# The tail of a recurrence layer as a pipeline of its own: statistics one block ahead, more PSUM banks, a third buffer for rows

## What was changed

The tail of the last pair gets code of its own. On TensorE the statistics of block b+1 stand ahead of the output products of block b. The statistics and the products use separate banks: statistics those of the recurrence's fractions, products a ring of four. A third buffer for `h` rows is laid over `ratio`, a second set of `spread` rows over `own`. Rows of block b+3 are asked for once the products of block b are made, ahead of the store of block b. Nothing of the tail stands between the last units but the square of block 0 on ScalarE and, behind the last fractions, its statistics on TensorE.

```diff
         def final_bank(i, b, n):
 
-            return final_ps[:, (5 * (i * STEPS + b) + n) % 3, :]
+            if i < pairs - 1:
+                return final_ps[:, (5 * b + n) % 3, :]
+            if n < 2:
+                return (frac_ps if b else final_ps)[:, n, :]
+            m = (3 * b + n - 2) % 4
+            return job_ps[:, m, :] if m < 3 else final_ps[:, 2, :]
+
+        def h_rows(i, b):
+            if i < pairs - 1:
+                return h_again[:, b % 2, :, :]
+            if b % 3 < 2:
+                return h_again[:, b % 3, :, :]
+            return ratio[:, :, :, :].rearrange("p u w n -> p (u w n)")[:, 0:TILES * T].rearrange("p (t n) -> p t n", t=TILES)
...
+        def spread_rows(i, b):
+            return own[:, :, 0, 0:T] if i == pairs - 1 and b % 2 else spread[:, :, :]
...
@@ sync: load_h @@
-                if b >= 2:
+                if i < pairs - 1 and b >= 2:
 
                     sp.wait_ge(out_made, i * BLOCKS + 3 * (b - 1))
-                sp.dma_start(h_again[:, b % 2, :, :], out_rows[order[i], :, :, piece(b)]).then_inc(h_again_in[b % 2], 16)
+                elif b >= 3:
+
+                    sp.wait_ge(out_made, i * BLOCKS + 3 * (b - 2))
+                elif b == 2:
+
+                    sp.wait_ge(folded, pairs * folds(UNITS))
+                sp.dma_start(h_rows(i, b), out_rows[order[i], :, :, piece(b)]).then_inc(h_in(i, b)[0], 16)
...
             def last_traffic(i):
 
-                for b in range(2):
+                for b in range(3):
                     load_h(i, b)
                     load_x_again(i, b)
                 for b in range(STEPS):
+                    if b + 3 < STEPS:
+                        load_h(i, b + 3)
+                        load_x_again(i, b + 3)
                     store_result(i, b)
-                    if b + 2 < STEPS:
-                        load_h(i, b + 2)
-                        load_x_again(i, b + 2)
                     if b < STEPS // 2:
...
@@ scalar @@
+            def tail(i):
+
+                mean_square(i, 0)
+                square(i, 1)
+                logarithm(i, 0)
+                other_deviations(i, 0)
+                for b in range(1, STEPS):
+                    mean_square(i, b)
+                    if b + 1 < STEPS:
+                        square(i, b + 1)
+                    logarithm(i, b)
+                    other_deviations(i, b)
...
-                    if i == pairs - 1 and v >= EARLY:
-                        final(i, v - EARLY)
+                    if i == pairs - 1 and v == UNITS - 2:
+                        square(i, 0)
...
@@ tensor @@
-                    if i == pairs - 1 and v >= EARLY:
-                        final(i, v - EARLY)
+                    if i == pairs - 1 and v == UNITS - 1:
+                        statistic(i, 0, 0)
+                        statistic(i, 0, 1)
...
-            for step in range(UNITS - EARLY, FINAL_UNITS):
-                final(pairs - 1, step)
+            last = pairs - 1
+            for b in range(STEPS):
+                if b + 1 < STEPS:
+                    statistic(last, b + 1, 0)
+                    if b == 0:
+                        ends(last, 0)
+                    statistic(last, b + 1, 1)
+                if b:
+                    ends(last, b)
+                middle(last, b)
...
@@ vector @@
-            for step in range(UNITS - EARLY, FINAL_UNITS):
-                final(pairs - 1, step)
+            last = pairs - 1
+            variance(last, 0)
+            for b in range(STEPS):
+                if b + 1 < STEPS:
+                    variance(last, b + 1)
+                for n in range(TILES):
+                    final_result(last, b, n)
```

More of the change, by code:

```diff
@@ L1309, in wkv_layer @@
         MIDDLE = 1
-        mean_sq = spread[:, 2, :]
         wk, wv, wr, wo = (sb(n, [P, 7, P]) for n in ("wk", "wv", "wr", "wo"))
@@ L1336, in wkv_layer @@
         h_again_in = [sem("h_again_in0"), sem("h_again_in1")]
+        last_h_in = [sem(f"last_h_in{n}") for n in range(3)]
         x_again_in, stored = [sem("x_again_in0"), sem("x_again_in1")], sem("stored")
+        last_x_in = [sem(f"last_x_in{n}") for n in range(3)]
         def piece(b):
@@ L1342, in final_bank, with h_in, x_in_at @@
         def final_bank(i, b, n):
-            return final_ps[:, (5 * (i * STEPS + b) + n) % 3, :]
+            if i < pairs - 1:
[10 more added lines that the diff above has]
+            return ratio[:, :, :, :].rearrange("p u w n -> p (u w n)")[:, 0:TILES * T].rearrange("p (t n) -> p t n", t=TILES)
+        def h_in(i, b):
+            return (h_again_in[b % 2], (b // 2 + 1) * 16) if i < pairs - 1 else \
+                (last_h_in[b % 3], (b // 3 + 1) * 16)
+        def x_in_at(i, b):
+            return (x_again_in[b % 2], (b // 2 + 1) * 16) if i < pairs - 1 else \
+                (last_x_in[b % 3], (b // 3 + 1) * 16)
+        def spread_rows(i, b):
+            return own[:, :, 0, 0:T] if i == pairs - 1 and b % 2 else spread[:, :, :]
         def x_at(i, b):
@@ L1388, in load_x_again @@
                     sp.wait_ge(out_seen, (i * STEPS + b) * TILES)
-                sp.dma_start(x_at(i, b), rows[order[i], :, :, piece(b)]).then_inc(x_again_in[b % 2], 16)
+                sp.dma_start(x_at(i, b), rows[order[i], :, :, piece(b)]).then_inc(x_in_at(i, b)[0], 16)
             def store_result(i, b):
@@ L1506, in store_h, with square, mean_square, deviation @@
                 act.dma_start(out_rows[order[i], :, t, c * T:(c + 1) * T], h[:, n, :]).then_inc(h_stored[n], 16)
+            def square(i, b):
+                act.wait_ge(*h_in(i, b))
+                act.wait_ge(stats_made, i * STEPS + b)
+                act.activation(squares[:, :, :], h_rows(i, b), ACT.Square).then_inc(squared, 1)
+            def mean_square(i, b):
+                act.wait_ge(stats_made, i * STEPS + b + 1)
+                act.wait_ge(scaled, i * BLOCKS + (b if i < pairs - 1 else max(b - 1, 0)) * TILES)
+                act.activation(spread_rows(i, b)[:, 2, :], final_bank(i, b, 0), ACT.Square).then_inc(squared, 1)
+            def deviation(i, b, image):
+                rows = spread_rows(i, b)
+                for half in (slice(0, 64), slice(64, 128)):
+                    ins = act.activation(rows[half, 2 * image, :], rows[64 * image:64 * image + 64, MIDDLE, :], ACT.Exp, scale=-0.5)
+                ins.then_inc(rs_ready, 1)
+            def logarithm(i, b):
+                rows = spread_rows(i, b)[:, MIDDLE, :]
+                act.wait_ge(var_ready, i * 2 * STEPS + 2 * b + 2)
+                act.activation(rows, rows, ACT.Ln).then_inc(rs_ready, 1)
+                act.wait_ge(rs_ready, i * 4 * STEPS + 4 * b + 1)
+                deviation(i, b, 0)
+            def other_deviations(i, b):
+                rows = spread_rows(i, b)[:, MIDDLE, :]
+                deviation(i, b, 1)
+                act.wait_ge(rs_ready, i * 4 * STEPS + 4 * b + 3)
+                act.activation(rows, rows, ACT.Exp, scale=-0.5).then_inc(rs_ready, 1)
             def final(i, v):
                 b, f = divmod(v, FRAME)
[L1511 to L1515, removed]
                 if f == 0 and b > 0:
-                    deviation(b - 1, 1)
-                    act.wait_ge(rs_ready, i * 4 * STEPS + 4 * (b - 1) + 3)
-                    act.activation(spread[:, MIDDLE, :], spread[:, MIDDLE, :], ACT.Exp, scale=-0.5).then_inc(rs_ready, 1)
+                    other_deviations(i, b - 1)
                 elif b == STEPS:
@@ L1523, in final @@
                 elif f == 1:
-                    act.wait_ge(h_again_in[b % 2], (i * STEPS // 2 + b // 2 + 1) * 16)
-                    act.wait_ge(stats_made, i * STEPS + b)
-                    act.activation(squares[:, :, :], h_again[:, b % 2, :, :], ACT.Square).then_inc(squared, 1)
+                    square(i, b)
                 elif f == 3:
-                    act.wait_ge(stats_made, i * STEPS + b + 1)
-                    act.wait_ge(scaled, i * BLOCKS + b * TILES)
-                    act.activation(mean_sq, final_bank(i, b, 0), ACT.Square).then_inc(squared, 1)
+                    mean_square(i, b)
                 elif f == 4:
[L1534 to L1537, removed]
+                    logarithm(i, b)
[5 more added lines that the diff above has]
+                for b in range(1, STEPS):
+                    mean_square(i, b)
+                    if b + 1 < STEPS:
+                        square(i, b + 1)
+                    logarithm(i, b)
+                    other_deviations(i, b)
             def recurrence(i, before):
@@ L1572, in _ @@
                     recurrence(i + 1, i)
-            for step in range(UNITS + 2 - EARLY, FINAL_UNITS):
-                final(pairs - 1, step)
+            tail(pairs - 1)
         @block.tensor
@@ L1619, in ends @@
             def ends(i, b):
[L1621 to L1624, removed]
+                rows = h_rows(i, b)
+                last = i == pairs - 1
+                if last:
```

(46 more changed lines are left out.)

## What the kernel has to compute

```python
x_bi = 0.5 * (x_fwd + x_bwd)
h = jax.nn.sigmoid(r) * x_bi
mu = jnp.mean(h, axis=-1, keepdims=True)
var = jnp.var(h, axis=-1, keepdims=True)
h = (h - mu) * jax.lax.rsqrt(var + LN_EPS) * ln_g + ln_b
out = jnp.einsum('btc,dc->btd', h, Wo)
return jnp.transpose(out, (0, 2, 1)).reshape(B, C, H, W)
...
x = x + _L2_conv_ref(_gn(x), L2_conv_Wk, L2_conv_Wv, L2_conv_Wr, L2_conv_Wo, ...)
```

## Where the time went without the edit

| | |
|---|---|
| time, median of 3 runs | 2579.18 us (2579.17 to 2581.6) |
| time of the profiled execution | 2578.78 us, its span 2577.0 us on core 1 |
| spans of the 8 cores | 2560.2 to 2577.0 us |
| busy, whole span | PE 84%, DVE 79%, ACT 64% |
| recurrence layer, start of the last pair's first statistics | 2162.67 us |
| stores of its blocks issued at | 2184.52, 2194.20, 2208.52, 2219.15, 2233.01, 2242.69, 2255.82 us; the last waits for a result of 2265.5 |
| first transfer of the next layer | 2269.93 us |

### Profiler output for the unedited kernel

One profiled execution on the slowest core, in us unless ns is written; L12 is line 12 of the kernel. 1 busy time (PEld: TensorE's weight loads), 2 busy tenths in 40 slices (PEclk: granted clock), 3 DMA queues, 4 the chain that ended last, 5 costly groups with the idle time before them and its releaser, 6 DMA issues. The chain is left out here.

```text
span 2577.0 us, 64453 instructions; the slowest of 8 cores (2560.2 to 2577.0 us)
## 1 busy us (share of the span) xinstructions
PE 2160.0 (84%) x26828; PEld 1492.9 (58%) x26828; DVE 2027.6 (79%) x4439; ACT 1645.1 (64%) x2505; POOL 399.9 (16%) x915
## 2 busy tenths in 40 slices
PE   3899999999999999766766588988999988866766
PEld 2799999999999965456644332333332332256644
DVE  5999989999898735655576599999999998664565
ACT  4999999999999812125523376776776776424523
POOL 2444444444444300000000000000000000000000
PEclk9999999999999989978778799999999999988768
DMA  8777767777777543173042200104112214762042
GB/s 277 241 236 241 239 234 238 237 237 237 236 240 236 173 140 131 62 214 99 35 138 74 76 9 25 53 13 135 37 65 78 83 48 166 246 202 100 15 158 99
DMA packets 112114, 373.71 MB, mean 145 GB/s; under 512 B 10064, under 2 KB 23120, under 8 KB 107856
## 3 DMA queue, kind: packets, MB, share of 16 engines
q1 hardware_dynamic: 104912, 357.01, 42.0%
q10 hardware_dynamic: 6912, 12.59, 1.3%
HBM read 306.21 MB, written 63.36 MB: 143 GB/s over the span
## 5 line engine op out<-in xcount | busy, mean ns | idle before, releaser
L274 ACT ACTIVATE stat_patches<-stat_patches,stat_shift,stat_rstd 128x384 f32<-128x384 f32 x1024 | 638.0, 695 | 82.6 <-POOL stat_shift L260 81.9
L413 DVE BATCH_NORM_STATS2 stat_raw<-stat_patches 64x6 f32<-64x384 f32 x1024 | 489.3, 535 | 23.4 <-DMA stat_patches<-patches 23.3
L303 PE MATMUL stat_conv_ps<-stat_patches,held 128*64 128x64 f32 x12288 | 414.3, 224 | 8.4 <-ACT stat_patches L274 5.0
L303 PEld LDWEIGHTS stat_conv_ps<-stat_patches,held 128*64 128x64 f32 x12288 | 384.6, 139 | 13.9 <-ACT stat_patches L274 5.9
L320 PE MATMUL stat_gram_ps<-stat_y 128*128 128x129 f32 x2048 | 296.7, 287 | 0.0
L320 PEld LDWEIGHTS stat_gram_ps<-stat_y 128*128 128x128 f32 x2048 | 247.8, 191 | 17.5 <-issue 0.2
L280 ACT ACTIVATE stat_y<-stat_conv_ps 128x384 f32<-128x384 f32 x256 | 217.5, 850 | 4.1 <-PE stat_conv_ps L303 3.9
L447 DVE COPY stat_y<-stat_conv_ps 128x384 f32<-128x384 f32 x256 | 210.9, 824 | 7.3 <-PE stat_conv_ps L303 7.3
L1775 DVE TENSOR_TENSOR_SCAN wkv_past<-wkv_own,wkv_past,wkv_gap 128x512 f32<-128x512 f32 x168 | 214.8, 1278 | 0.0
L258 POOL TENSOR_TENSOR stat_rstd<-stat_var,stat_half 128x8 f32<-128x8 f32 x128 | 212.9, 1663 | 10.7
L1677 PE MATMUL wkv_frac_ps<-wkv_past,wkv_past_diag 128*128 128x512 f32 x288 | 166.0, 660 | 57.3 <-DVE wkv_past L1775 57.1
(11 more groups left out here) (278 smaller groups left out, 4191.9 us busy)
## 6 DMA issues: line engine op xcount, KB each, us to landing
stat_patches<-patches SPq DMA_DIRECT2D x256, 768.0 KB, 4.5
held<-after SPq DMA_DIRECT2D x20, 768.0 KB, 9.2
held<-after SPq DMA_DIRECT2D x5, 3072.0 KB, 15.1
f_again<-after SPq DMA_DIRECT2D x16, 768.0 KB, 5.4
after<-wkv_h ACTq DMA_DIRECT2D x48, 256.0 KB, 2.0
wkv_h_again<-after SPq DMA_DIRECT2D x16, 768.0 KB, 7.0
held<-L_toeplitz SPq DMA_DIRECT2D x1, 6144.0 KB, 23.6
held<-x SPq DMA_DIRECT2D x3, 2048.0 KB, 16.9
```

Source lines behind the costliest of these rows:

```text
L274: ins = act.activation(at, at, ACT.Relu, bias=shift[:, n // 2 % 2, k:k + 1], scale=rstd[:, n // 2 % 2, k:k + 1])
L303: ins = pe.matmul(conv_ps[64 * image:64 * image + 64, b % BANKS, PATCHES * c:PATCHES * (c + 1)], toeplitz[:, CHUNK * (s % CHUNKS) + GROUP ...
L413: ins = dve.bn_stats(raw[:, s % 2, image * JOBS + g, :], patches[0:64, s % BUFFERS, image, GROUP * g:GROUP * (g + 1), :].rearrange("p c n ...
```

## Timing with the edit

The edit hardly moved the run time (-0.44%).

The changed kernel takes 2568.84 us at the median of 6 runs against 2579.18, a ratio of 0.9956 with a 95% interval of [0.9938, 0.9975]: 0.44% faster, about 11 us by the ratio and 10 by the medians. The interval is 6 to 16 us.

What follows compares the result with a forecast made beforehand. The last 105 us of the recurrence layer bind, with TensorE, h-row loads and a ScalarE-VectorE chain taking turns. Ending at 2249.7 against 2266.2 saves 16.5 us; less 2 to 3 of new waits, 2565.5 us, between 2560.5 and 2571.5.

Steps and rivals of the forecast that it cites:

- TensorE should run through: Tail blocks: 4.2 us first statistics, seven blocks of about 9.4, then 5.3 of outputs, ending at 2245.
- The recurrence ends about 5 us earlier: End of recurrence: first-row wait (4.08 us) and squaring (1.49) on ACT move behind the exponentials; first statistics near 2170.
- I count 2 to 3 us of new waits: Tail loads: one period of 9.3 us from request to use, against up to 10.65 taken; 2 to 3 us lost.
- no lost clock: TensorE in the tail: moves from late starts to continuous work, so no clock loss was expected.
- The last results: End of the tail: the last three results add about 4.5 us on DVE, ending at 2249.7 against 2266.2 before.
- The way to the other side: Tail rival: queued loads land late, blocks stay at 13 us, late first outputs add 3: 2582 us; chance of slower 0.02.

## Looking back

### Why the prediction was right, and where its sum was off

**The outcome.** Forecast were 2565.5 us, 13.7 less than before, and 2560.5 to 2571.5 as the range. Measured were 2568.84 us, about 10 less; the ratio's interval is 6 to 16 us less. The direction and the range held. By the time alone the forecast of 13.7 cannot be told from what was measured. By the stretch, from the request of the hand-over rows near the end of the recurrence to the next layer, the saving was over-estimated: 14.0 us forecast, 8.5 measured, in one execution. That the number came this close is in part luck, for the sum gave weight to parts that bring nothing or cost, and put the clock at nothing.

**The main cause** is that the rows of `h` are asked for with a longer lead, so TensorE no longer stands still for them. In the kernel before, it waited 9.3 us a core behind the recurrence and ran for a while at the lower clock: 81.5 us from the end of the recurrence to the last product, of which it was busy for 70.2. Given the third buffer and the earlier requests and nothing else, the kernel before waited 0.15 us and was busy for 66.3 at full clock, and the stretch from the hand-over request to the next layer fell from 120.8 to 107.7 us; the whole change reached 112.3. A third buffer with the old, late requests gave 106.8, early requests with the old two buffers 109.2. By the stretch each of these alone is better than the whole change. By the times they cannot be told from it: the ratio to before is 0.9947 with buffer and requests together, 0.9969 with the early requests alone and 0.9956 with the whole change, and the intervals overlap; the third buffer with late requests has too few executions for one.

**"With statistics one block ahead, banks of their own and loads asked for once the products are made, TensorE should run through."** With all three it did not quite: it waited 4.1 us a core. Of the three it is the sooner loads that carry the gain, with the third buffer, which this step did not name. The statistics ahead are what keeps TensorE from running through. With the whole change kept and only the statistics put back in their place, blocks lasted TensorE 9.17 us, no core waited for rows and the stretch was 108.7 us. The forecast counted the order as a part of the gain. It brings none: statistics one block ahead read their rows one block sooner, which spends the lead that the third buffer had bought. In an undisturbed block rows are used 9.0 us after their request with the statistics ahead and 18.2 us with them in place; with them ahead TensorE waited on every core. The price of 3.6 us in the stretch (112.3 against 108.7) is from one execution of each kernel, and the times do not separate the two (ratios to before of 0.9956 and 0.9938).

**"The recurrence ends about 5 us earlier", as ScalarE no longer waits for the first rows there.** Right, at 4.3 us: the last gating, which ends the recurrence, came 26.0 us after the hand-over request instead of 30.3. But work moved with it: behind the last gating TensorE has 202 matmuls instead of 188, 4.6 us more at full clock. The kernel before with only these steps moved later shows what that is worth alone: ratio 0.9999 [0.9988, 1.001]. The time moves behind the recurrence; it does not go away.

**"I count 2 to 3 us of new waits", taken back from the gain.** This is the term that was mis-sized, together with "no lost clock". The sum's run through without waits comes to about 71 us from last gating to last product, and 70.9 was measured with the four hand-over loads left out. With them the changed kernel took 76.9, so waits and clock cost 6.0 us: 4.1 of waiting, and 1.9 because TensorE's same 202 matmuls took 72.8 us instead of 70.9, at a granted clock of 0.96 to 1.00 instead of 1.00. I had compared a lead of 9.3 us with landings of at most 10.65, seen in the kernel before. In the changed kernel one load on core 0 took 13.4 us to land; without the hand-over loads the two loads into the same buffer took 5.9. The last results also took 5.8 us behind the last product, not 4.5.

**The base.** The sum was made on core 1 of the profiled execution, the slowest, whose stretch was 124.6 us where the mean core had 120.8. For the changed kernel it comes to 110.6 us (last result 2249.7, plus 3.7 to the next layer, plus 2.5 of waits, less the request at 2145.3), and 112.3 was measured in the mean. So of the 5.5 us by which the saving in the stretch was too large (14.0 against 8.5), 3.8 lie in the base and 1.7 in the terms. A look at the other seven cores before would have shown the larger part. The slowest core need not have the longest tail: in the changed kernel it had the shortest, 109.6 us.

**The way to the other side** was that loads queue and land late anyway and blocks stay at 13 us. The first half of it is real: landings of 9.5 and 13.4 us on core 0 are longer than the 9.0 us of lead. The second holds for single blocks only: from the first statistic of one block to that of the next, each core had one to three late blocks, of 10.3 to 14.7 us, and the others stayed near the 9.2 of a block that waits for nothing.

The Trainium skill, page "Perfetto Trace Analysis", section "Optimization Strategy", reads the same gap repeated on the engine that should be full as a possible sign that room for the next tile is missing. Here the trace agrees: the repeated wait at the first statistic of a block, on core 1 of up to 3.5 us, went away with a third buffer. It went nearly as far with two buffers and a sooner request, so the missing thing was lead, and room is one way to get it.

### What to carry to other kernels

When an engine waits for loaded rows, write down for each load its lead, from the moment its buffer is free and the request can go out to the first use, and compare it with the landing times under the load that the changed order will make, not the present one. Moving a consumer one stage ahead shortens the lead by a stage: added together with a buffer it can eat what the buffer gives. Try the cheap halves first (a request ahead of a store, one more buffer) and read the stretch on all cores; the slowest core of one execution is no base, as its stretch was the longest of the eight before and the shortest after.

### What the runs showed of the hardware

The landing time of a load of 768 KB depends on what else is transferred. On core 0 the median of the loads of `h` was 6.3 us in the changed kernel without the hand-over loads, 9.5 with them, and 11.9 with the hand-over loads and the statistics of a block put back ahead of its own products. In that last kernel TensorE waits for none of them though they are the slowest. So a long landing by itself says nothing of harm; the lead beside it does.

The cores differ by the same transfers. In the changed kernel the stretches of the 8 cores spread over 6.7 us, and without the hand-over loads over 0.5 us, in one execution each.

A wait of TensorE costs more than itself. In the kernel before, from the last gating to the last product, waits for rows took 9.3 us a core, and the same 188 matmuls took 70.2 us at a granted clock of 0.92 to 0.96, where they took 66.3 at 1.00 once the rows came in time.
